# High and low parts of the stationary operands stored side by side, and the weights of conv2 moved by 64 bytes

## The chip, the cores and the metric

The kernel runs on one core of a Trainium2 chip. The metric is the time of one execution on the device in microseconds (us). Three runs of the kernel before gave 189.14, 190.01 and 190.16 us, so the median is 190.01 us.

## What is computed

One layer of a vision tower in float32, for a batch of 4 with 512 tokens and 256 channels. Cut to what matters:

```python
h = einsum('bhid,oi,od->bho', x, weighted_sum, weight)      # x is (4, 512, 256, 4)
h = h + attn(layernorm(h))                                  # linear attention, then an MLP:
#   hdd = gelu(einsum('bnc,hc->bnh', xn2, conv1_w) + conv1_b)   (256 -> 512)
#   x   = x + gamma * (einsum('bnh,ch->bnc', hdd, conv2_w) + conv2_b)   (512 -> 256)
h = h + ffn(layernorm(h))                                   # a 256 x 256 matrix from the Fourier side
```

## The kernel before

One core does everything. A product in float32 is made of three matmuls in `float32r`: every operand is split into a high part (rounded to `float32r`) and a low part (the rest), and `split_mm` (lines 292 to 296) adds high x high, low x high and high x low in one PSUM bank. Of the three, the first and third load the same high part as the stationary operand and the second loads the low part; the moving operand is the high part twice and then the low part.

```python
nc.tensor.matmul(bank_ap, w_hi, m_hi_, start=first, stop=False)
nc.tensor.matmul(bank_ap, w_lo, m_hi_, start=False, stop=False)
return nc.tensor.matmul(bank_ap, w_hi, m_lo_, start=False, stop=last)
```

The arguments named `w_hi`, `w_lo` are the stationary ones (128 columns, read by a weight load, LDWEIGHTS), those named `m_hi_`, `m_lo_` the moving ones. The profile names a matmul's inputs moving first: `ps<-wtok_hi,xhi_ring` has `wtok_hi` moving and `xhi_ring` stationary.

Three buffers of 128 partitions x 16 KB each matter here. `x_ring` holds x as it lands, four slots of 1024 columns; `xhi_ring` and `xlo_ring` hold its high and low parts. Later the same memory holds the gelu values: `g` in `x_ring`, and `ghi` and `glo` as views of `xhi_ring` and `xlo_ring`, two batches of four slices of 512 columns.

The stages, in TensorE's order (written out by hand, lines 567 to 660):

- Token mixing of the first batch (`first_tok_mix`, lines 317, 324, 328, 96 matmuls) and of the other three (`tok_mix` through `split_mm`, lines 294 to 296, 4 tiles of 24 matmuls for each batch). The stationary operand is a slice of `xhi_ring` or `xlo_ring`, the moving one 256 columns of `wtok_hi` or `wtok_lo`.
- q, k and v (`qkv`, lines 436, 438, 440 with 512 moving columns, and lines 294 to 296 with 256), the small products of the linear attention, and `attention`.
- `conv1` (512 moving columns of `xn_hi`, `xn_lo`), gelu, `conv2` (stationary a slice of `ghi` or `glo`, 256 moving columns of `c2_hi` or `c2_lo`, 12 matmuls for each of 16 tiles), and `ffn` (stationary `xn_hi`, `xn_lo`, 256 moving columns of `m_hi`, `m_lo`). Transposes (line 355) stand between.

ScalarE makes each high part by a copy (`copy`, line 666, called by `x_split`, `first_x_split`, `lead_x_split` and `gelu_hi`). VectorE makes each low part by a subtraction of the high part (`first_x_lo_split`, line 1058; `x_lo_split`, line 1063; `gelu_lo`, line 1244). TensorE waits for each by a semaphore. Nothing else writes the two rings, and GpSimd and the DMA queues never touch them.

Tensors lie in a partition in the order in which they are made. Two unused tensors of `HALF_LINE` = 16 floats (64 bytes), `half_line_w` and `half_line_qkv`, push what follows by 64 bytes. Taken modulo 128 bytes, the rings, `xn_hi` and `xn_lo` start at 0 in the kernel before, and `wtok_hi`, `wtok_lo`, `qkv_hi`, `qkv_lo`, `c1_hi`, `c1_lo`, `c2_hi`, `c2_lo`, `m_hi` and `m_lo` at 64.

## Time and profile before

| | |
|---|---|
| median of three runs | 190.01 us |
| the profiled execution, its own time | 189.53 us |
| its span, from the first to the last instruction | 187.8 us |
| TensorE matmuls busy | 182.3 us, 97% |
| VectorE, ScalarE, GpSimd busy | 141.2, 114.8, 31.8 us |
| granted TensorE clock | 1.00 in the whole span, the higher of its two levels (2.4 GHz) |

A matmul's recorded duration includes its way through the array, and the next one starts long before that. So the measure of TensorE's speed is the distance from one matmul's start to the next one's, called pitch below. The span begins after some launch work, and the execution's own time is 1.7 us longer than the span.

### The profile page before, as it was taken

To read this page: it belongs to the slowest core of one execution; us is meant where nothing else is said; L and a number is where in the kernel's file an instruction comes from. 1 tells how busy PE (TensorE), PEld (TensorE's weight loads), DVE (VectorE), ACT (ScalarE), POOL (GpSimd) and SP (SyncE) were. 2 spreads that over 40 slices of the span, in tenths; PEclk is the share of its full clock that TensorE was granted. 3 is DMA by queue.
4 is the path that set the end of the run, shared out by engine and by line. 5 is a ranking of instruction groups with operands and counts; after the bars stand their busy time and mean duration, and the time that the engine had idled before them with its cause. 6 is when DMAs were issued, how large, how long until landed. Compare 5 with 4: busy or idle time off the path is not lost.

```text
span 187.8 us, 3490 instructions
## 1 busy us (share of the span) xinstructions
PE 182.3 (97%) x1344; PEld 171.8 (91%) x1344; DVE 141.2 (75%) x279; ACT 114.8 (61%) x225; POOL 31.8 (17%) x35
## 2 busy tenths in 40 slices
PE   7799999999999999999999999999999999999994
PEld 7689999999999898899998999888998899999993
DVE  2539965969698546893981996999874995898985
ACT  3348749886563896582287378999796633622220
POOL 3054050130610300000002000200130200020571
PEclk9999999999999999999999999999999999999999
DMA  4994879837200000000000000000000001101105
GB/s 148 346 390 132 305 277 360 278 120 256 83 0 3 0 0 0 3 0 0 0 3 0 0 0 5 2 0 0 3 0 0 3 0 56 56 3 47 65 5 223
DMA packets 5488, 14.91 MB, mean 79 GB/s; under 512 B 736, under 2 KB 1376, under 8 KB 5472
## 3 DMA queue, kind: packets, MB, share of 16 engines
q1 hardware_dynamic: 5472, 14.69, 21.6%
q8 instruction: 11, 0.18, 0.4%
q14 instruction: 5, 0.04, 0.1%
HBM read 12.59 MB, written 2.10 MB: 78 GB/s over the span
## 4 chain that ended last, share of the span: by engine, by line
PE 90%; DMA 3%; SPq 2%; DVE 1%; ACT 1%; POOL 1%; issue 0%; POOLq 0%
PE ps L294 20%; PE ps L295 20%; PE ps L296 20%; PE ps L355 7%; PE ps L436 4%; PE ps L440 4%; PE ps L438 4%; PE ps L462 4%; DMA v<-lead 3%; PE ps L501 2%; PE ps L328 2%; PE ps L317 2%; SPq L252 2%; PE ps L324 2%; PE ps L412 1%; DVE xn_lo L1238 1%
## 5 line engine op out<-in xcount | busy, mean ns | idle before, releaser
L666 ACT ACTIVATE xhi_ring<-x_ring 128x512 fp32r<-128x512 f32 (+2 forms) x37 | 27.5, 755 | 5.8 <-DMA x_ring<-lead 3.5
L294 PE MATMUL ps<-wtok_hi,xhi_ring 128*128 128x256 f32 x96 | 27.0, 282 | 0.0
L296 PE MATMUL ps<-wtok_lo,xhi_ring 128*128 128x256 f32 x96 | 26.8, 280 | 0.0
L295 PE MATMUL ps<-wtok_hi,xlo_ring 128*128 128x256 f32 x96 | 26.8, 279 | 0.0
L666 ACT ACTIVATE xn_hi<-ps 128x512 fp32r<-128x512 f32 x24 | 13.1, 594 | 12.2 <-PE ps L355 12.2
L805 ACT ACTIVATE x_ring<-ps,vecs 128x512 f32<-128x512 f32 x16 | 11.0, 685 | 14.2 <-PE ps L296 14.0
L295 PEld LDWEIGHTS ps<-wtok_hi,xlo_ring 128*128 128x128 f32 x96 | 18.0, 188 | 0.0
L294 PEld LDWEIGHTS ps<-wtok_hi,xhi_ring 128*128 128x128 f32 x96 | 18.0, 187 | 0.0
L296 PEld LDWEIGHTS ps<-wtok_lo,xhi_ring 128*128 128x128 f32 x96 | 18.0, 187 | 0.0
L294 PE MATMUL ps<-c_hi,xhi_ring 128*128 128x256 f32 x64 | 17.9, 280 | 0.0
L295 PE MATMUL ps<-c_hi,xlo_ring 128*128 128x256 f32 x64 | 17.7, 277 | 0.0
L296 PE MATMUL ps<-c_lo,xhi_ring 128*128 128x256 f32 x64 | 17.7, 277 | 0.0
L981 POOL TENSOR_TENSOR r<-ss,minus_half 128x4 f32<-128x4 f32 x4 | 4.8, 1196 | 72.5 <-ACT xn L783 50.8
L1063 DVE TENSOR_TENSOR xlo_ring<-x_ring,xhi_ring 128x1024 fp32r<-128x1024 f32 x12 | 14.5, 1220 | 2.7 <-ACT xhi_ring L666 2.6
L1244 DVE TENSOR_TENSOR xlo_ring<-x_ring,xhi_ring 128x512 fp32r<-128x512 f32 x16 | 11.0, 688 | 7.2 <-ACT xhi_ring L666 7.1
L976 POOL TENSOR_TENSOR r<-st,minus_half 128x8 f32<-128x8 f32 x4 | 9.3, 2323 | 34.5 <-DVE st L1110 34.5
L737 ACT ACTIVATE k<-ps 128x256 f32<-128x256 f32 x16 | 6.1, 379 | 14.1 <-PE ps L440 14.1
L294 PE MATMUL ps<-xn_hi,c_hi 128*128 128x512 f32 x32 | 13.3, 417 | 0.2 <-DVE xn_lo L1238 0.2
L436 PE MATMUL ps<-qkv_hi,xn_hi 128*128 128x512 f32 x32 | 13.1, 409 | 0.0
L295 PE MATMUL ps<-xn_hi,c_lo 128*128 128x512 f32 x32 | 12.6, 394 | 0.0
L296 PE MATMUL ps<-xn_lo,c_hi 128*128 128x512 f32 x32 | 12.6, 394 | 0.0
L440 PE MATMUL ps<-qkv_hi,xn_lo 128*128 128x512 f32 x32 | 12.6, 393 | 0.0
(143 smaller groups left out, 538.0 us busy)
## 6 DMA issues: line engine op xcount, KB each, us to landing
x_ring<-x SPq DMA_DIRECT2D x12, 512.0 KB, 4.8
out<-h SPq DMA_DIRECT2D x7, 256.0 KB, 2.0
x_ring<-lead SPq DMA_DIRECT2D x3, 512.0 KB, 7.7
wtok<-conv_w SPq DMA_DIRECT2D x2, 512.0 KB, 3.9
wtok<-qkv_w SPq DMA_DIRECT2D x1, 768.0 KB, 7.5
k<-lead SPq DMA_DIRECT2D x1, 512.0 KB, 4.5
x_ring<-chan SPq DMA_DIRECT2D x1, 512.0 KB, 3.6
v<-lead SPq DMA_DIRECT2D x1, 384.0 KB, 6.3
```

The costliest lines, as they stand in the source:

```text
L294: nc.tensor.matmul(bank_ap, w_hi, m_hi_, start=first, stop=False)
L295: nc.tensor.matmul(bank_ap, w_lo, m_hi_, start=False, stop=False)
L296: return nc.tensor.matmul(bank_ap, w_hi, m_lo_, start=False, stop=last)
L355: mm = nc.tensor.transpose(ps[:, bank, (c * PAIR + t) * P:(c * PAIR + t + 1) * P], tiles[:, PAIR * p + t, c * P:(c + 1) * P], ident[:])
L436: nc.tensor.matmul(ps[:, bank, :], xn_hi[:, b, c, rows], qkv_hi[:, c, C:3 * C], start=(c == 0), stop=False)
L438: nc.tensor.matmul(ps[:, bank, :], xn_hi[:, b, c, rows], qkv_lo[:, c, C:3 * C], start=False, stop=False)
L440: mm = nc.tensor.matmul(ps[:, bank, :], xn_lo[:, b, c, rows], qkv_hi[:, c, C:3 * C], start=False, stop=(c == CH - 1))
L666: nc.scalar.activation(dst, src, ACT.Copy).then_inc(done, 1)
L805: nc.scalar.activation(g[:, j, :], ps[:, CONV1_BANKS[(HT * b + j) % 2], :], ACT.Gelu, bias=vecs[:, V_CONV1B + j:V_CONV1B + j + 1]).then_in ...
L976: nc.gpsimd.tensor_tensor(r1[:, b].rearrange("p n t -> p (n t)"), st1[:].rearrange("p n t -> p (n t)"), minus_half[:], ALU.pow).then_inc(r ...
L1063: nc.vector.tensor_tensor(xlo_ring[:, d, :], x_ring[:, d, :], xhi_ring[:, d, :].bitcast(F32), ALU.subtract).then_inc(xlo_ready, 1)
L1244: nc.vector.tensor_tensor(glo[:, b % 2, j, :], g[:, j, :], ghi[:, b % 2, j, :].bitcast(F32), ALU.subtract).then_inc(gelo_ready, 1)
```

## The change

The two rings become one tensor, `x_parts`, with a last axis of 2: element 0 is the high part and element 1 the low part. `xhi_ring` and `xlo_ring` are now views of it with a step of 8 bytes between neighbouring elements, where they were contiguous. The views `ghi` and `glo` follow. A slice of 128 columns now reaches over 1024 bytes of a partition, where it reached over 512. `x_parts` has the size and the place of the two old tensors, so nothing before or behind it moves.

A third pad of 64 bytes stands ahead of `c2_hi`, and a fourth behind `c2_lo`. Modulo 128 bytes `c2_hi` and `c2_lo` now start at 0, where they started at 64; `m_hi`, `m_lo` and all that follows move by 128 bytes and so keep their place modulo 128. `wtok_hi` and `wtok_lo` stay at 64.

No instruction is added, removed or moved on any engine, no semaphore and no DMA changes. In the changed program the profile's names `xhi_ring` and `xlo_ring` both become `x_parts`, and lines from 137 on move down by one or two.

```diff
         x_ring = sb("x_ring", [P, D, CH * T])
-        xhi_ring = sb("xhi_ring", [P, D, CH * T], F32R)
-        xlo_ring = sb("xlo_ring", [P, D, CH * T], F32R)
+        x_parts = sb("x_parts", [P, D, CH * T, 2], F32R)
+        xhi_ring, xlo_ring = x_parts[:, :, :, 0], x_parts[:, :, :, 1]
         g = x_ring[:, 0:2, :].rearrange("p a n -> p (a n)").rearrange("p (j n) -> p j n", j=HT)
...
         c1_lo = sb("c1_lo", [P, CH, HID], F32R)
+        sb("half_line_c2", [P, HALF_LINE])
         c2_hi = sb("c2_hi", [P, HT, C], F32R)
         c2_lo = sb("c2_lo", [P, HT, C], F32R)
+        sb("half_line_ffn", [P, HALF_LINE])
         m_hi = sb("m_hi", [P, CH, C], F32R)
```

## Rows read from the trace of the kernel before

**Rows 1.** The page: busy time of each engine, and the chain by engine.

```profile
PE 182.3 (97%) x1344; PEld 171.8 (91%) x1344; DVE 141.2 (75%) x279; ACT 114.8 (61%) x225; POOL 31.8 (17%) x35
...
PE 90%; DMA 3%; SPq 2%; DVE 1%; ACT 1%; POOL 1%; issue 0%; POOLq 0%
```

**Rows 2.** Instructions of lines 317 to 328 and 294: count, ns min/median/max, start us.

```profile
L317 PE MATMUL ps<-wtok_hi,xhi_ring x32: 279/279/384, 4.3 to 20.9; 128*128 128x256 f32 x32
...
L294 PEld LDWEIGHTS ps<-wtok_hi,xhi_ring x96: 187/187/190, 21.9 to 58.1; 128*128 128x128 f32 x96
L294 PE MATMUL ps<-wtok_hi,xhi_ring x96: 279/279/365, 22.0 to 58.2; 128*128 128x256 f32 x96
...
L294 PE MATMUL ps<-c_hi,xhi_ring x64: 276/276/367, 132.2 to 178.1; 128*128 128x256 f32 x64
```

**Rows 3.** TensorE in order of time, token mixing: start us, duration us, line, operands.

```profile
36.08 0.28 PE L295 MATMUL ps<-wtok_hi,xlo_ring 128*128 128x256 f32 x1
...
37.49 0.28 PE L295 MATMUL ps<-wtok_hi,xlo_ring 128*128 128x256 f32 x1
```

**Rows 4.** TensorE in order of time: conv2 of one tile, then ffn, then conv1.

```profile
150.49 0.28 PE L294 MATMUL ps<-c_hi,xhi_ring 128*128 128x256 f32 x1
...
150.84 0.28 PE L294 MATMUL ps<-c_hi,xhi_ring 128*128 128x256 f32 x1
...
151.86 0.28 PE L294 MATMUL ps<-m_hi,xn_hi 128*128 128x256 f32 x1
...
153.22 0.39 PE L294 MATMUL ps<-xn_hi,c_hi 128*128 128x512 f32 x1
```

**Rows 5.** TensorE in order of time, ffn near the end, after transposes.

```profile
178.97 0.28 PE L295 MATMUL ps<-m_hi,xn_lo 128*128 128x256 f32 x1
...
180.15 0.28 PE L296 MATMUL ps<-m_lo,xn_hi 128*128 128x256 f32 x1
```

**Rows 6.** The chain in order of time (start us, us, what): eight transposes.

```profile
42.84 0.87 PE ps L355 x8
```

**Rows 7.** Groups by line: count, busy us, mean ns of one, idle before.

```profile
L666 ACT ACTIVATE xhi_ring<-x_ring 128x512 fp32r<-128x512 f32 x23 | 14.2, 629 | 1.4 <-DMA x_ring<-lead 1.0
L666 ACT ACTIVATE xhi_ring<-x_ring 128x1024 fp32r<-128x1024 f32 x12 | 12.5, 1052 | 1.9 <-DMA x_ring<-x 1.0 <-PE ps L296 0.9
...
L1063 DVE TENSOR_TENSOR xlo_ring<-x_ring,xhi_ring 128x1024 fp32r<-128x1024 f32 x12 | 14.5, 1220 | 2.7 <-ACT xhi_ring L666 2.6
L1244 DVE TENSOR_TENSOR xlo_ring<-x_ring,xhi_ring 128x512 fp32r<-128x512 f32 x16 | 11.0, 688 | 7.2 <-ACT xhi_ring L666 7.1
```

**Rows 8.** Busy us of each engine in the stretches of three batches of token mixing.

```profile
19.35:31.28 11.93, 11.93 (x104) 11.93 (x104) 8.08 (x18) 8.52 (x12) 2.56 (x1) 1.00 0.85 315
31.28:43.47 12.19, 12.19 (x108) 12.19 (x106) 10.52 (x20) 9.94 (x15) 2.55 (x1) 1.00 0.67 226
43.47:55.65 12.18, 12.18 (x108) 12.18 (x106) 10.13 (x24) 6.99 (x13) 3.95 (x3) 1.00 0.27 102
```

**Rows 9.** The same view for the stretch of conv1, conv2 and ffn.

```profile
143.00:175.00 32.00, 32.00 (x239) 30.13 (x238) 26.48 (x56) 13.85 (x22) 2.76 (x2) 1.00 0.08 31
```

**Rows 10.** Who waited for whom (us in total, times, longest): TensorE for a ring.

```profile
PE ps L317 <- ACT xhi_ring L666: 1.3, 3, 0.7
```

## The prediction

> **What bounds the kernel now.** I read the page's busy times first, then the chain [rows 1]. TensorE is busy in 182.3 of 187.8 us and makes up 90% of the chain, and the granted clock is full throughout. What the kernel costs is therefore the number of matmuls times their pitch, and an edit that moves no instruction can change the time only through the pitch, or by making VectorE or ScalarE so slow that TensorE has to wait. TensorE waits for a ring 1.3 us in all, three times, near the start [rows 10].
>
> The second view is TensorE in order of time. In token mixing, 12 matmuls of 256 moving columns take 37.49 - 36.08 = 1.41 us, a pitch of 117.5 ns [rows 3]. In conv2, 9 matmuls of the same form take 151.86 - 150.84 = 1.02 us, or 113.3 ns, and the 12 of ffn behind them 153.22 - 151.86 = 1.36 us, also 113.3 ns [rows 4]. Near the end the same ffn, with the same operands, runs 10 matmuls in 180.15 - 178.97 = 1.18 us, 118 ns [rows 5]. So one form of matmul has two levels in this kernel, and the recorded durations show them too: 279 ns median in all 96 high x high matmuls of token mixing, 276 ns in those of conv2 [rows 2]. All of these have the stationary operand at 0 and the moving one at 64 modulo 128 bytes, so it is not the 64-byte place alone that picks the level. Below both lies a third number: eight transposes take 0.87 us, 109 ns each [rows 6], and each of them also loads 128 stationary columns. That many columns can thus be loaded and used within 109 ns. So between 4 and 9 ns of each pitch above it are something else.
>
> What differs between the streams is their speed over the memory. While one matmul reads 256 moving columns (1024 bytes of a partition), the next one's load reads 128 stationary columns: 512 bytes in the kernel before, 1024 bytes with the step of 8 bytes. With the change the two walk at the same speed over the same number of bytes; before, the load walked at half of it. If these nanoseconds come from the two streams meeting in the same part of the memory, a fixed distance between them decides each matmul alike; a changing one gives a meeting now and then.
>
> **Part 1, the loads of token mixing.** Stationary operands from the rings: lines 317, 324 and 328 32 times each, and three times 96 in lines 294 to 296, together 384. All of it is on the chain. No row shows a load with a step between its elements, so I bound its cost from both sides. The lower end is the transposes' pitch: 384 x (117.5 - 109) = 3.3 us less [rows 3, 6]. The upper end within the same kind of effect is one level more, that is 117.5 + 4.2 = 121.7 ns: 384 x 4.2 = 1.6 us more. I take the lower of the two levels that the same form already shows, 113.3 ns, since it is the nearest row in form and duration: 384 x (117.5 - 113.3) = 1.6 us less.
>
> **Part 2, the loads of conv2.** 3 x 64 = 192 matmuls. They already run at 113.3 ns except for the first three of a tile, which take 150.84 - 150.49 = 0.35 us instead of 0.34 [rows 4]. Over 16 tiles that is 0.2 us to gain. The ends: 192 x (113.3 - 109) = 0.8 us less, and two levels up (8.4 ns) 1.6 us more. The shift of `c2_hi` and `c2_lo` by 64 bytes costs nothing in itself. It only changes which half of 128 bytes the moving stream reads, and I give it no term of its own, since the rows show both levels at one and the same place. That m moves by 128 bytes changes nothing for the ffn.
>
> **Part 3, ScalarE and VectorE.** 37 copies write a ring and 36 subtractions read the high part and write the low part, now with steps of 8 bytes. Their cost for one element comes from two sizes: VectorE (1220 - 688) / 512 = 1.04 ns, ScalarE (1052 - 629) / 512 = 0.83 ns [rows 7], about one element per cycle. No row has a long stream with a step. Below, nothing can be gained, since they already take an element per cycle. Above, I take twice the time for each element, 1.06 us more for a subtraction of 1024 columns. I take zero, since four bytes per element and lane are moved either way. The cover of a small rise is large: VectorE is busy 10.52 and 10.13 us of 12.2 us in a batch [rows 8] and 26.48 of 32 us later [rows 9], and no matmul of lines 294 to 296 waits for a ring [rows 10].
>
> What is late next if TensorE gets faster: a batch of 12.19 us becomes 11.8 us, and VectorE's 10.52 us and ScalarE's 9.94 us still fit [rows 8]. For x's own transfers ScalarE waits 1.0 us in all [rows 7]. So the gain in token mixing isn't given back.
>
> **A rule against the change.** A load of 128 columns touches 32 stretches of 16 bytes in the kernel before and 64 with the change. The Trainium skill, page "Advanced Engine Details and Errata", section "SBUF Cachelines", says that SBUF has lines of 16 bytes, that a new line at each access costs, and that two hits on a line are needed to absorb the latency. A step of 8 bytes gives exactly two hits, so by that rule the load and the operations of part 3 stay at full speed and the sum stands; if this load counted as one hit to a line, the sum would be the fifth rival's. No row here shows a step of 8 bytes.
>
> **The sum.** Of the profiled execution's own 189.53 us, 1.6 + 0.2 = 1.8 us go, which leaves 187.7. The median of the runs is 0.5 us above that execution, so I forecast 190.0 - 1.8 = 188.2 us.
>
> **The rivals.**
>
> 1. Gain down to the transposes' level: both streams at one speed never meet, and all 576 matmuls fall to 109 ns. 3.3 + 0.8 = 4.1 us less, 185.9 us. For it: the transposes read four bytes for each stationary and each moving column at the same pace and reach 109 ns [rows 6]. Against it: they read moving columns at half the speed.
>
> 2. Nothing changes: the pitch doesn't depend on how the stationary operand lies, 190.0 us. For it: the two levels in ffn with the same operands [rows 4, 5], which points to how a stretch is entered rather than to addresses. The Trainium skill, page "TensorE: Matmul & The Clock Gate", section "Step-by-step: what each phase is for", has the same result by its rule that TensorE reads moving and stationary operands through two independent ports, so that a load doesn't take bandwidth from the running matmul. The rows agree only in part: a pitch of 117.5 against 113.3 ns for one form is more than two independent ports explain.
>
> 3. Slower, by more meetings: a load that covers 1024 bytes crosses twice as many boundaries, and each can hold up the moving stream. At a fixed distance that is bad, it happens in every matmul. It would lift token mixing by one level (384 x 4.2 = 1.6 us) and conv2 from 113.3 ns by two, to 121.7 (192 x 8.4 = 1.6 us), also because the shift of 64 bytes puts both streams of conv2 at the same place modulo 128: 3.2 us more, 193.2 us. It decides from 0.95 us / 576 = 1.6 ns of pitch on. For it: the extra time of today's pitch has to come from somewhere, and twice the crossings is the plain reading. Against it: only that conv2 is at the low level today with a load of the same tensors.
>
> 4. Slower, by VectorE: at twice the time for each element, four subtractions of 1024 columns put 4.3 us on a batch. 8.08, 10.52 and 10.13 us become 12.3, 14.8 and 14.4 against 11.9, 12.2 and 12.2 us [rows 8], so TensorE waits 0.4 + 2.6 + 2.2 = 5.2 us: 195.2 us. It decides from about 30% more time per element on (1.3 us of the 4.3, which fills the 11.8 us of the second batch).
>
> 5. The load at half speed: 109 ns becomes 218 for all 576 matmuls, 384 x 100.5 + 192 x 104.7 = 58.7 us more, 248.7 us. For it speaks only the doubled reach; it decides as soon as a load takes longer than the 113 to 118 ns that it now has.
>
> **How the numbers follow.** Forecast (about 188.2): 0.36. Rival 1 (185.9): 0.12. Rival 2 (190.0): 0.22. Rival 3 (193.2): 0.20. Rival 4 (195.2): 0.06. Rival 5 (248.7): 0.04. A measurement of this kernel can tell about 0.5%, 0.95 us, from no change. Faster by more than that: 0.36 + 0.12 = 0.48. Within: 0.22. Slower: 0.20 + 0.06 + 0.04 = 0.30. For 8 in 10 the range leaves out rivals 4 and 5 and the tails of 1 and 3. It reaches from 185.2 (rival 1 with the runs' own scatter) to 194.0 (rival 3 with a little of rival 4). The range of the forecast's case alone is 187.2 to 189.0.
>
> **What the changed profile would show.** Right: the matmul rows with `x_parts` at 276 ns instead of 279 in token mixing, 12 matmuls in 1.36 us instead of 1.41, a batch about 0.4 us shorter, the subtractions still at 1220 and 688 ns, the copies at 1052 and 629 ns. Rival 1: 12 matmuls in 1.31 us. Rival 2: the pitches of before in both stretches. Rival 3: 12 matmuls in 1.46 us, and conv2 above 117 ns. Rival 4: waits of TensorE for `x_parts` and longer rows of VectorE. Rival 5: load rows far above 188 ns. The prediction is wrong if the level of token mixing doesn't move although the loads now reach over 1024 bytes, or if it moves up. It is right for a wrong reason if conv2 gains more than token mixing.

## The result, and the profile after

The changed kernel takes 191.18 us (median of 8 runs, 190.98 to 192.35), the kernel before 189.34 us (8 runs on the same chip, 188.74 to 190.16). The ratio is 1.0101, with a 95% interval of 1.0071 to 1.0131. It is slower by about 1%, where 188.2 us and a gain had been forecast. The time lies inside the range of 185.2 to 194.0 us. The forecast had started from a median of three runs, 190.0 us, which is 0.7 us above the median of eight. The profiled execution took 191.03 us, its span 189.3 us.

The page of the changed kernel: busy time of each engine, granted clock in 40 slices, and the chain by engine.

```profile
PE 184.5 (97%) x1344; PEld 174.2 (92%) x1344; DVE 141.4 (75%) x279; ACT 116.6 (62%) x225; POOL 31.8 (17%) x35
...
PEclk9999999999999999999999999999999999999999
...
PE 91%; DMA 3%; SPq 2%; ACT 1%; DVE 1%; POOL 1%; issue 0%; POOLq 0%
```

Against [rows 1] the bound is still TensorE, at the same clock and with the same 1344 matmuls. Its busy time rose by 2.2 us. So what counts is the pitch, in the same stretches as before: TensorE in order of time (start us, duration us, line, operands), first token mixing, then conv2, ffn and conv1 of one tile. The line numbers are two higher than before.

```profile
36.14 0.28 PE L296 MATMUL ps<-wtok_hi,x_parts 128*128 128x256 f32 x1
...
37.58 0.28 PE L296 MATMUL ps<-wtok_hi,x_parts 128*128 128x256 f32 x1
...
151.20 0.28 PE L296 MATMUL ps<-c_hi,x_parts 128*128 128x256 f32 x1
...
152.64 0.29 PE L296 MATMUL ps<-m_hi,xn_hi 128*128 128x256 f32 x1
...
154.04 0.39 PE L296 MATMUL ps<-xn_hi,c_hi 128*128 128x512 f32 x1
```

Twelve matmuls of token mixing take 37.58 - 36.14 = 1.44 us, a pitch of 120 ns, against 117.5 ns in [rows 3]. Twelve of conv2 take 152.64 - 151.20 = 1.44 us, again 120 ns, against 113.3 ns in [rows 4]. The ffn behind it takes 1.40 us, 116.7 ns, against 113.3 ns. No operand of that ffn changed in form or in place modulo 128.

The instructions of line 296: count, ns min/median/max, start us, form.

```profile
L296 PEld LDWEIGHTS ps<-wtok_hi,x_parts x96: 194/198/200, 21.7 to 58.7; 128*128 128x128 f32 x96
L296 PE MATMUL ps<-wtok_hi,x_parts x96: 282/283/372, 21.8 to 58.8; 128*128 128x256 f32 x96
L296 PEld LDWEIGHTS ps<-c_hi,x_parts x64: 194/196/202, 132.4 to 179.4; 128*128 128x128 f32 x64
L296 PE MATMUL ps<-c_hi,x_parts x64: 278/282/377, 132.6 to 179.5; 128*128 128x256 f32 x64
```

The loads are the new thing: 198 ns instead of 187 [rows 2], while the matmuls went from 279 to 283 and from 276 to 282 ns.

The groups of ScalarE and VectorE: count, busy us, mean ns of one, idle before.

```profile
L668 ACT ACTIVATE x_parts<-x_ring 128x1024 fp32r<-128x1024 f32 x12 | 13.6, 1151 | 2.5 <-DMA x_ring<-x 1.7 <-PE ps L298 0.7
...
L1065 DVE TENSOR_TENSOR x_parts<-x_ring,x_parts 128x1024 fp32r<-128x1024 f32 x12 | 14.5, 1222 | 3.4 <-ACT x_parts L668 3.4
```

ScalarE's copies of 1024 columns grew by 9% (1052 to 1151 ns), VectorE's subtractions by 2 ns (1220 to 1222) [rows 7]. TensorE's wait for a ring did not grow: 1.3 us in three times before [rows 10], 0.6 us in one after.

```profile
PE ps L319 <- ACT x_parts L668: 0.6, 1, 0.6
```

**Where the time went.** Adding the distances from each matmul's start to the next one's by stretch, over the whole trace, gives the account below. The first 24 matmuls of token mixing are left out in both kernels, since their start varies with the first transfers.

| stretch, matmuls | before, us | after, us | difference |
|---|---|---|---|
| token mixing, 360 | 43.02 | 43.90 | +0.88 |
| conv2, 192 | 22.55 | 23.47 | +0.92 |
| ffn, 95 | 11.15 | 11.31 | +0.16 |
| attention (g with qz), 96 | 11.46 | 11.29 | -0.17 |
| q, 256 columns, 96 | 12.41 | 12.35 | -0.06 |

These sum to 1.73 us. From the first counted matmul to the end the changed kernel takes 1.76 us more. It reached that matmul 0.3 us earlier (12.87 against 13.17 us), so the two spans differ by 1.5 us. The loss lies in the two stretches that the change touches, 1.80 us together, and a few tenths moved in stretches that it leaves alone. In token mixing the mean of the distances below 140 ns rose from 117.8 to 120.7 ns, which is 1.0 us for 360 matmuls. Fewer long distances (waits and entries into a stretch: five instead of eight) gave the rest back.

### The profile page after: what moved, and what is told of

It reads as the page before. It is cut to its first block, busy times and chain, and to the rows that moved or that the text cites. A ratio compares the mean times of both kernels' runs of the same rounds, so it can differ in the third digit from the quotient of the medians.

```text
span 189.3 us, 3490 instructions
## 1 busy us (share of the span) xinstructions
PE 184.5 (97%) x1344; PEld 174.2 (92%) x1344; DVE 141.4 (75%) x279; ACT 116.6 (62%) x225; POOL 31.8 (17%) x35
## 4 chain that ended last, share of the span: by engine, by line
PE 91%; DMA 3%; SPq 2%; ACT 1%; DVE 1%; POOL 1%; issue 0%; POOLq 0%
PE ps L296 20%; PE ps L298 20%; PE ps L297 20%; PE ps L357 7%; PE ps L438 4%; PE ps L442 4%; PE ps L440 4%; PE ps L464 4%; DMA v<-lead 3%; PE ps L503 2%; PE ps L319 2%; PE ps L330 2%; SPq L254 2%; PE ps L326 2%; PE ps L414 1%; DVE xn_lo L1240 1%
## 5 line engine op out<-in xcount | busy, mean ns | idle before, releaser
L668 ACT ACTIVATE x_parts<-x_ring 128x512 fp32r<-128x512 f32 (+2 forms) x37 | 29.6, 818 | 6.4 <-DMA x_ring<-lead 3.5
L296 PE MATMUL ps<-wtok_hi,x_parts 128*128 128x256 f32 x96 | 27.5, 286 | 0.0
L297 PE MATMUL ps<-wtok_hi,x_parts 128*128 128x256 f32 x96 | 27.2, 284 | 0.0
L298 PE MATMUL ps<-wtok_lo,x_parts 128*128 128x256 f32 x96 | 27.2, 284 | 0.0
L298 PEld LDWEIGHTS ps<-wtok_lo,x_parts 128*128 128x128 f32 x96 | 19.0, 198 | 0.0
L297 PEld LDWEIGHTS ps<-wtok_hi,x_parts 128*128 128x128 f32 x96 | 19.0, 198 | 0.0
L296 PEld LDWEIGHTS ps<-wtok_hi,x_parts 128*128 128x128 f32 x96 | 19.0, 198 | 0.0
L296 PE MATMUL ps<-c_hi,x_parts 128*128 128x256 f32 x64 | 18.2, 285 | 0.0
L297 PE MATMUL ps<-c_hi,x_parts 128*128 128x256 f32 x64 | 18.1, 283 | 0.0
L298 PE MATMUL ps<-c_lo,x_parts 128*128 128x256 f32 x64 | 18.1, 283 | 0.0
L1065 DVE TENSOR_TENSOR x_parts<-x_ring,x_parts 128x1024 fp32r<-128x1024 f32 x12 | 14.5, 1222 | 3.4 <-ACT x_parts L668 3.4
L1246 DVE TENSOR_TENSOR x_parts<-x_ring,x_parts 128x512 fp32r<-128x512 f32 x16 | 11.0, 690 | 7.8 <-ACT x_parts L668 7.7
L296 PEld LDWEIGHTS ps<-c_hi,x_parts 128*128 128x128 f32 x64 | 12.5, 196 | 0.5
L297 PEld LDWEIGHTS ps<-c_hi,x_parts 128*128 128x128 f32 x64 | 12.5, 196 | 0.3
```

The source lines that it names most:

```text
L668: nc.scalar.activation(dst, src, ACT.Copy).then_inc(done, 1)
L1065: nc.vector.tensor_tensor(xlo_ring[:, d, :], x_ring[:, d, :], xhi_ring[:, d, :].bitcast(F32), ALU.subtract).then_inc(xlo_ready, 1)
L1246: nc.vector.tensor_tensor(glo[:, b % 2, j, :], g[:, j, :], ghi[:, b % 2, j, :].bitcast(F32), ALU.subtract).then_inc(gelo_ready, 1)
```

## The experiments

Two theories stood against each other after the result. **Reach** (theory 1 in the expectations): a stream can walk over the memory only at a certain speed, so a load with a step of 8 bytes becomes as long as the matmul itself. From bench_b on it is sharpened to **lines** (theory 3): the memory hands each stream one stretch of 16 bytes, a line, at a time, and such a load costs 64 lines instead of 32. **Place**, which the expectations call meetings (theory 2): the pitch depends on where the two streams lie modulo 128 bytes, and the shift of `c2` to 0 did the harm. Rival 3's own mechanism is a third: more boundaries crossed for the bytes spanned.

**bench_a: the streams alone.** Loops of matmuls on one load form and one moving form each; `stepped(tile, first, n, step)` takes every step-th element:

```diff
+for i in range(96):  # load contiguous, moving at 64
+    nc.tensor.matmul(ps[:, 0, 0:256], stepped(st, base(i, 1), P, 1), m64[:, 0:256], ...)
+for i in range(96):  # load with a step of 8 bytes, moving at 0
+    nc.tensor.matmul(ps[:, 2, 0:256], stepped(st, base(i, 2), P, 2), m0[:, 0:256], ...)
```

> This kernel leaves the layer out: it runs only streams of matmuls on parts of x, one form after the other (24 to a PSUM group, stationary operand changed at every matmul, twice high and once low as in the kernel), and then single copies of ScalarE and subtractions of VectorE. Theory 1 (reach): a load of 128 columns with a step of 8 bytes takes about 10 ns longer by itself (188 -> 198 ns recorded), since a stream can walk over only some 8.7 to 9 bytes of a partition per ns, and at 256 moving columns the load then sets the pitch. It expects a pitch of 120 ns for step 8 bytes with the moving operand at 64 and at 0 modulo 128 alike, about 117 ns with 64 moving columns against 109 ns for step 4, about 176 ns for a step of 12 bytes, 235 ns for 16 bytes, and no change at 512 moving columns with a step of 8 bytes (229 ns). At a step of 32 bytes it is 235 ns if lines of 16 bytes count and 470 ns if bytes do. Theory 2 (meetings): the longer load is a collision with the moving stream. It expects the pitches at 64 and at 0 to differ by 4 ns or more for the step of 8 bytes, and 109 ns with 64 moving columns, where the moving stream is over after a quarter of the load. ScalarE's copies with a written step of 8 bytes: 1150 against 1050 ns by theory 1, 1050 by theory 2 (TensorE is idle then). VectorE at 0.96 elements per ns walks 7.7 bytes per ns and stays at 1220 ns by theory 1; at 16 bytes both engines slow down clearly.

TensorE in order of time, one row for each loop: start us, duration us, line, operands, count. L116 is the step of 8 bytes with the moving operand at 0, L118 the contiguous load with it at 0, L120 contiguous at 32.

```profile
42.08 11.68 PE L116 MATMUL ps<-m,st 128*128 128x256 f32 x96
53.59 11.68 PE L118 MATMUL ps<-m,st 128*128 128x256 f32 x96
65.11 11.48 PE L120 MATMUL ps<-m,st 128*128 128x256 f32 x96
76.42 15.31 PE L122 MATMUL ps<-m,st 128*128 128x64 f32 x96
```

From one row's start to the next, over 96 matmuls: the step at 0 (53.59 - 42.08) / 96 = 119.9 ns, contiguous at 0 120.0 ns, contiguous at 32 (76.42 - 65.11) / 96 = 117.8 ns. Both causes exist, then, and they don't add up: either alone gives 120 ns. A stepped load with the moving operand at 64 gave 120 ns too (median), the contiguous one there 118. The clock fell to 0.50, the lower of the two levels, after the first 51 matmuls of the first loop with 64 columns (L122). Those 51, at 1.00, had a pitch of 111.6 ns with a contiguous load. The stepped loads that were to be compared with it at 64 columns all ran at 0.50, so that comparison is missing. With 512 columns, at 1.00 again, the step of 8 bytes gave 233.3 ns, the same as the contiguous load (233 ns, median).

Two loops at 0.50 still tell lines from bytes: loads with a step of 16 bytes (L128) and of 32 bytes (L130), each with 64 moving columns. Both touch 128 lines, over 2048 and 4096 bytes.

```profile
122.27 11.37 PE L128 MATMUL ps<-m,st 128*128 128x64 f32 x48
133.45 11.61 PE L130 MATMUL ps<-m,st 128*128 128x64 f32 x48
```

Twice the reach costs 2% more time, so a load pays for lines and not for bytes.

The same kernel timed ScalarE and VectorE on 1024 columns. Groups: count, busy us, mean ns. L67, L70 and L73 are ScalarE's writes with steps of 4, 8 and 16 bytes; L86, L89 and L92 are VectorE's.

```profile
L73 ACT ACTIVATE a_out<-src 128x1024 fp32r<-128x1024 f32 x6 | 12.0, 2004 | 0.2
...
L70 ACT ACTIVATE a_out<-src 128x1024 fp32r<-128x1024 f32 x6 | 6.7, 1115 | 0.2
L67 ACT ACTIVATE a_out<-src 128x1024 fp32r<-128x1024 f32 x6 | 6.3, 1056 | 200.3 <-PE ps L144 200.1
...
L92 DVE TENSOR_TENSOR d_out<-src 128x1024 fp32r<-128x1024 f32 x6 | 11.8, 1974 | 0.2
L89 DVE TENSOR_TENSOR d_out<-src 128x1024 fp32r<-128x1024 f32 x6 | 7.4, 1226 | 0.2
...
L86 DVE TENSOR_TENSOR d_out<-src 128x1024 fp32r<-128x1024 f32 x6 | 7.4, 1225 | 262.7 <-ACT a_out L79 262.5
```

Steps of 8 bytes cost ScalarE 59 ns and VectorE nothing (1 ns); steps of 16 bytes cost both about 750 to 950 ns.

**step_only: the step without the pads.**

```diff
-        xhi_ring = sb("xhi_ring", [P, D, CH * T], F32R)
-        xlo_ring = sb("xlo_ring", [P, D, CH * T], F32R)
+        x_parts = sb("x_parts", [P, D, CH * T, 2], F32R)
+        xhi_ring, xlo_ring = x_parts[:, :, :, 0], x_parts[:, :, :, 1]
```

> The changed kernel without the two pads of 64 bytes around the weights of conv2: only the step of 8 bytes. Theory 1 (reach): pitch 120 ns in token mixing and in conv2, the same time as the changed kernel, ratio to before about 1.010. Theory 2 (meetings): the shift of conv2's weights is what lifts conv2 from 113 to 120 ns; without it conv2 is at 113 to 115 ns and the ratio is about 1.004.

**c2_only: the pads without the step.**

```diff
+        sb("half_line_c2", [P, HALF_LINE])
         c2_hi = sb("c2_hi", [P, HT, C], F32R)
         c2_lo = sb("c2_lo", [P, HT, C], F32R)
+        sb("half_line_ffn", [P, HALF_LINE])
```

> The kernel before with the two pads alone, no step. Theory 1 (reach): loads stay at 188 ns, conv2 at 113 ns, ratio 1.000. Theory 2 (meetings): both streams of conv2 at the same place modulo 128 bytes, conv2 at 117 to 120 ns and 0.8 to 1.3 us more, ratio 1.004 to 1.007.

**tok_step: the step in the rings of x alone**, the gelu halves contiguous.

```diff
-        ghi = xhi_ring[:, :, :].rearrange("p a n -> p (a n)").rearrange(...)
+        parts_flat = x_parts[:].rearrange("p a n k -> p (a n k)")
+        ghi = parts_flat[:, 0:D * CH * T].rearrange("p (r j n) -> p r j n", r=2, j=HT)
```

> The step of 8 bytes in token mixing alone: the gelu halves lie contiguous in the same memory and conv2's weights stay where they were. Theory 1 (reach): token mixing at 120 ns (384 x 2.7 = 1.0 us more), conv2's loads at 188 ns and its pitch near 113 ns, ratio about 1.005. Theory 2 (meetings) expects the same of token mixing, so this run does not tell the two apart there; it tells how the 1.8 us split between the stages.

**gelu_step: the step in the gelu halves alone**, the rings of x contiguous, `c2` left at 64. It completes the four.

```diff
+        xhi_ring = parts_flat[:, 0:D * CH * T].rearrange("p (a n) -> p a n", a=D)
+        ghi_flat = x_parts[:, :, :, 0]
```

> The step of 8 bytes in the gelu halves alone: token mixing reads contiguous halves of the same memory, and conv2's weights stay at 64 modulo 128. Theories 1 and 3: token mixing at 118 ns with loads of 188 ns, conv2 at 120 to 121 ns, 192 x 6.5 = 1.2 us more, ratio about 1.006. A theory of meetings that depends on the 64 bytes alone expects conv2 to stay at 113 ns and the ratio at 1.000.

The four, with the sums of the trace worked out as above:

| kernel | ratio (95%) | token mixing | conv2 | ffn |
|---|---|---|---|---|
| before | 1 | 43.02 | 22.55 | 11.15 |
| changed | 1.0101 (1.0071 to 1.0131) | 43.90 | 23.47 | 11.31 |
| step_only | 1.0118 (1.0083 to 1.0152) | 43.90 | 23.52 | 11.35 |
| c2_only | 1.0038 (1.0013 to 1.0062) | 43.02 | 23.39 | 11.06 |
| tok_step | 1.0044 (1.0024 to 1.0064) | 43.80 | 22.55 | 11.15 |
| gelu_step | 1.0094 (1.0056 to 1.0131) | 42.52 | 23.53 | 11.35 |

TensorE in order of time, twelve matmuls of conv2 to the first of ffn, in c2_only (above) and in tok_step (below):

```profile
149.87 0.28 PE L296 MATMUL ps<-c_hi,xhi_ring 128*128 128x256 f32 x1
...
151.30 0.28 PE L296 MATMUL ps<-m_hi,xn_hi 128*128 128x256 f32 x1
```

```profile
152.14 0.28 PE L295 MATMUL ps<-c_hi,x_parts 128*128 128x256 f32 x1
...
153.51 0.28 PE L295 MATMUL ps<-m_hi,xn_hi 128*128 128x256 f32 x1
```

With the pads and no step, conv2 takes 1.43 us for twelve. With neither (tok_step has no pads, and a contiguous load in conv2), 1.37 us. In the whole stretch the step alone costs conv2 1.0 us, the pads alone 0.84 us, and both together 0.92 us. Each of them suffices to bring conv2 from 113 to 120 ns. That the two don't add up is what a bound does, and it agrees with the streams measured alone. Token mixing has the same 0.8 to 0.9 us in every kernel whose rings of x are stepped, and its mean pitch (distances below 140 ns) is 120.0 to 120.7 ns there, against 116.4 to 117.8 ns in those with contiguous rings. So the whole loss is the step's; the pads add nothing on top of it and would have cost 0.4% by themselves.

Four things do not fit as neatly. c2_only went against the reach theory, which had put it at 1.000. gelu_step was slower than expected (1.0094 instead of about 1.006), and its trace accounts for only 0.8 us from the first counted matmul on, against 1.8 us by the ratio; it has four runs. And the trace of step_only holds 0.6 us in the transposes of xn that the changed kernel's has not, a wait that is taken up under tok112. ffn, whose own operands the step does not touch, rose from 11.15 to 11.35 us in step_only and gelu_step, the kernels in which conv2 ahead of it is stepped and nothing else moved.

**bench_b: lines or bytes spanned.** The load now has steps of 4, 8, 12 and 16 bytes (32, 64, 96 and 128 lines over 512 to 2048 bytes). The moving operand is also read in groups of 4 elements out of 8 (64 lines over 2048 bytes) and of 2 out of 4 (128 lines over the same bytes). The place of the moving operand is stepped by 16 bytes, each behind 512-column matmuls and behind fp32 ones.

```diff
+for i in range(48):  # 96 lines
+    nc.tensor.matmul(..., stepped(st, base(i, 3), P, 3), m64[:, 0:256], ...)
+for i in range(48):  # 64 lines over 2048 bytes
+    nc.tensor.matmul(..., stepped(st, base(i, 1), P, 1), grouped(m64, 0, 256, 4, 8), ...)
```

> The layer is left out again: streams of 48 matmuls, each behind six matmuls of 512 moving columns (the first eight and the last eight streams) or behind those and two float32 matmuls (the middle eight). Two questions. First, the place: eight places of the moving operand modulo 128 bytes, 16 apart, with contiguous loads at 0. If the place decides the level, the pitch is the same in both series and changes with the place, 120 ns at 0 and 118 or 113 ns elsewhere; if the entry decides, the series differ and the places do not. Second, what a stream pays for. Theory 3 (lines): any stream, of a load, of the moving operand or of ScalarE and VectorE, fetches at most one line of 16 bytes in about 1.77 ns (0.564 lines per ns, from the earlier streams: moving step 8 bytes 128 lines in 228 ns, ScalarE step 16 bytes 1024 lines in about 1800 ns), and a load adds about 6.7 ns to its own stream before the next matmul starts. It expects for loads with steps of 8, 12 and 16 bytes 64, 96 and 128 lines, pitches of 120, 177 and 234 ns; with 512 moving columns and a step of 12 bytes no change (233 ns). Moving columns in groups of four, every second line left out: 64 lines, so 113 to 118 ns although they span 2048 bytes; in groups of two: 128 lines, 228 ns. A theory of reach in bytes expects 228 ns for both. ScalarE: write steps of 8 and 12 bytes 1115 and about 1560 ns, groups of four no rise (1056 ns), groups of two 1115 ns. VectorE at a step of 12 bytes about 1520 ns.

The same view, TensorE in order of time. L198, L202 and L206 are loads with steps of 8, 12 and 16 bytes, L210 and L214 moving operands in groups of 4 and of 2; L130 and L172 are one contiguous form with the moving operand at 64, behind 512-column matmuls and behind fp32 matmuls; L194 is that form again behind 512-column matmuls, its moving operand 4096 bytes further on and so at 64 as well, the same tensor that L198 to L214 read. L218 and L222 have 512 moving columns, with a load step of 12 bytes and contiguous.

```profile
49.78 5.60 PE L130 MATMUL ps<-m,st 128*128 128x256 f32 x48
55.22 1.53 PE L132 MATMUL ps<-m,st 128*128 128x512 f32 x6
...
107.91 5.90 PE L172 MATMUL ps<-m,st 128*128 128x256 f32 x48
...
137.47 5.82 PE L194 MATMUL ps<-m,st 128*128 128x256 f32 x48
...
144.51 5.92 PE L198 MATMUL ps<-m,st 128*128 128x256 f32 x48
150.27 1.54 PE L200 MATMUL ps<-m,st 128*128 128x512 f32 x6
151.65 8.43 PE L202 MATMUL ps<-m,st 128*128 128x256 f32 x48
159.91 1.54 PE L204 MATMUL ps<-m,st 128*128 128x512 f32 x6
161.29 11.25 PE L206 MATMUL ps<-m,st 128*128 128x256 f32 x48
172.38 1.55 PE L208 MATMUL ps<-m,st 128*128 128x512 f32 x6
173.76 5.91 PE L210 MATMUL ps<-m,st 128*128 128x256 f32 x48
179.51 1.55 PE L212 MATMUL ps<-m,st 128*128 128x512 f32 x6
180.90 11.06 PE L214 MATMUL ps<-m,st 128*128 128x256 f32 x48
191.78 1.56 PE L216 MATMUL ps<-m,st 128*128 128x512 f32 x6
193.17 11.46 PE L218 MATMUL ps<-m,st 128*128 128x512 f32 x48
...
205.87 11.36 PE L222 MATMUL ps<-m,st 128*128 128x512 f32 x48
```

Start of the next row minus start of the row, over 48:

| what is stepped | lines | pitch, ns | ns for one line |
|---|---|---|---|
| nothing, behind 512 columns (L130) | moving 64 | 5.44 us / 48 = 113.3 | 1.77 |
| nothing, behind 512 columns, moving tensor of the rows below (L194) | moving 64 | 5.65 / 48 = 117.7 | 1.84 |
| load, 8 bytes (L198) | load 64 | 5.76 / 48 = 120.0 | 1.88 |
| load, 12 bytes (L202) | load 96 | 8.26 / 48 = 172.1 | 1.79 |
| load, 16 bytes (L206) | load 128 | 11.09 / 48 = 231.0 | 1.80 |
| moving, groups of 4 (L210) | moving 64 | 5.75 / 48 = 119.8 | 1.87 |
| moving, groups of 2 (L214) | moving 128 | 10.88 / 48 = 226.7 | 1.77 |

The first distance of each row still belongs to what stands ahead; without it the steps of 12 and 16 bytes have 173.3 and 233.3 ns. L194's end is taken from the start of L196, 143.12 us. The last two rows reach over the same 2048 bytes, and one takes nearly twice the time of the other. So the moving stream, too, pays for the 16-byte lines it touches and not for the bytes spanned, and rival 3's meetings by boundary crossed are out. Behind a longer matmul a stepped load all but hides: at 12 bytes, 48 matmuls of 512 columns take 11.46 us against 11.36 (2 ns each), where 256 columns took 8.43 against 5.82. The load acts as a bound of its own beside the moving stream, and not as a cost on top of it. ScalarE and VectorE follow the same number. Groups, mean ns of one: ScalarE's writes with a step of 12 bytes (L76) and in groups of 4 (L82), VectorE's with 12 bytes (L95). With 4 and 8 bytes they took what they took in bench_a.

```profile
L76 ACT ACTIVATE a_out<-src 128x1024 fp32r<-128x1024 f32 x6 | 9.3, 1552 | 0.2
...
L82 ACT ACTIVATE a_out<-src 128x1024 fp32r<-128x1024 f32 x6 | 6.3, 1056 | 0.2
```

```profile
L95 DVE TENSOR_TENSOR d_out<-src 128x1024 fp32r<-128x1024 f32 x6 | 9.2, 1525 | 0.2
```

From 8 to 12 bytes ScalarE touches 256 more lines and takes 437 ns more, 1.71 ns a line; from 12 to 16 bytes (2004 ns in bench_a) 452 ns, 1.77 ns. VectorE from 12 to 16 bytes: 449 ns, 1.75 ns. In groups of 4 elements ScalarE skips half the lines and loses nothing. At 8 bytes its two elements of a line take 2 x 0.83 = 1.66 ns [rows 7], just under a line's 1.77, and it slows down. VectorE's two take 2 x 1.04 = 2.08 ns, just over, and it doesn't. In the kernel the slowdown is larger, 99 ns instead of 59, which these runs don't explain.

**before_again: the kernel before, unchanged,** to see whether the levels come back.

> The kernel before, once more, for a second profile. If the two levels of 113 and 118 ns in stretches that no edit touches (q, attention, ffn) are set by addresses, this profile has each stretch at the level of the first. If they are set by how a stretch is entered, some stretches sit at the other level. All theories expect loads at 188 ns and conv2 not above 118 ns.

It took 189.91 us, and each stretch was at its level of before: without the distances above 140 ns, q at 117.8, attention at 116.7 and conv2 at 114.7 ns in the mean. Conv2, ffn and attention agree within 0.01 us, q within 0.02. In these two executions the levels belong to the program and are no scatter. Token mixing has the same pitch (117.8 ns) but 42.74 us instead of 43.02, by waits in its first batch; a difference of that size in its sum says nothing.

**bench_c: finer places.** The same loops with the moving operand at steps of 4 bytes, and 512 columns at steps of 16.

```diff
+for i in range(48):  # moving at 4
+    nc.tensor.matmul(..., stepped(st, base(i, 1), P, 1), m0[:, 1:257], ...)
```

> The layer is left out: streams of matmuls, each behind six of 512 moving columns, with the moving operand at finer places modulo 128 bytes (contiguous loads at 0), then 512 moving columns at eight places, then loads with a step of 8 bytes at three places. Theory 3 (lines): with the step of 8 bytes the load's 64 lines set the pitch, so it is 120 ns at 16, 64 and 112 alike, although contiguous loads gave 115, 113 and 113 ns there. A theory in which the place decides for stepped loads too expects less than 118 ns at 112. For contiguous loads the floor should be 64 lines x 1.77 = 113.3 ns at 256 columns and 226.7 ns at 512, reached at some places, with 120 ns near 0, where both streams walk in step.

The mean pitch with 256 contiguous columns, in ns, from the starts in the traces of bench_b (every 16 bytes) and bench_c, without the first eight matmuls of a row:

| place | 0 | 4 | 8 | 16 | 32 | 48 | 64 | 80 | 96 | 104 | 112 | 116 | 124 |
|---|---|---|---|---|---|---|---|---|---|---|---|---|---|
| pitch | 119.9 | 122.9 | 116.6 | 116.6 or 113.3 | 116.7 | 118.4 | 113.3 or 117.8 | 119.9 or 118.4 | 119.9 | 119.9 | 113.7 | 121.7 | 117.8 |

At 16, 64 and 80 two levels came up, and the pair at 64, 113.3 and 117.8 ns, is the one on which the prediction rested. What ran ahead does not settle which. At 64, 113.3 ns came behind 512 columns (L130) and 117.8 behind fp32 (L172), but also 117.8 behind 512 columns when the moving operand lay 4096 bytes further on and wrote another PSUM bank (L194). At 16, one form behind the same fp32 matmuls had 113.3 ns in bench_b (above) and 116.7 in bench_c (below):

```profile
85.69 5.70 PE L154 MATMUL ps<-m,st 128*128 128x256 f32 x48
```

```profile
182.95 5.85 PE L208 MATMUL ps<-m,st 128*128 128x256 f32 x48
```

At 112 it was 113.7 ns from both. With 512 columns it lay between 226.7 ns (at 0) and 233.3 ns (at 32 and 96). With the load stepped by 8 bytes it was 118.3, 121.7 and 120.2 ns at 16, 64 and 112, where 120 had been expected at all three: the place still moves it by a nanosecond or two, but never near 113. In all these streams the load lay at 0 and only the moving operand's place was varied.

**pad128: a pad of 128 bytes alone,** which changes no place modulo 128.

```diff
         c2_lo = sb("c2_lo", [P, HT, C], F32R)
+        sb("line_ffn", [P, 2 * HALF_LINE])
```

> The kernel before with 128 unused bytes ahead of m_hi: conv2's weights stay at 64 modulo 128, and all that lies behind them moves by 128 bytes as in the changed kernel. In the changed kernel the untouched matmuls of q and of the attention ran at 113 to 114 ns instead of 118. If that comes from what was moved by 128 bytes (the identity of the transposes, g_hi), this kernel shows it too, with conv2 at 113 ns: 0.3 to 0.6 us less, ratio 0.997 to 0.998. If it comes from the step or from conv2's place, it shows nothing: ratio 1.000.

The kernel's time stayed (1.0003, see the table below), but the levels moved. Attention fell from 11.46 to 11.29 us, a mean pitch of 114.8 instead of 116.7 ns, and it has these 11.29 us in the changed kernel and in c2_only too, which also have everything behind `c2` 128 bytes further on. So the 0.17 us that the changed kernel gained there come from that shift, although it keeps every place modulo 128. ffn rose by 0.08 us. The place modulo 128 is therefore not all of an address that counts.

**tok16 and tok112: the weights of token mixing at other places.** Contiguous rings, `wtok` at 16 and at 112 modulo 128 instead of 64. tok16 has an offset of 4 elements instead of 28.

```diff
-        sb("half_line_w", [P, HALF_LINE])
-        wtok_hi = sb("wtok_hi", [P, D, CH * C], F32R)
+        wtok_parts = sb("wtok_parts", [P, 4144], F32R)
+        wtok_hi = wtok_parts[:, 28:28 + D * CH * C].rearrange("p (d n) -> p d n", d=D)
```

> The kernel before with wtok_hi and wtok_lo at 16 instead of 64 modulo 128 bytes, nothing else moved. The single streams had 116.6 ns there behind 512-column matmuls and 113.3 ns behind float32 ones, against 113.3 and 117.8 at 64. If place and entry decide, token mixing, which is entered from float32 matmuls or a wait, goes from 118 to 113-115 ns: 384 x 3 to 4.5 = 1.2 to 1.7 us less, ratio 0.991 to 0.994. If the entry alone decides: ratio 1.000.

> The kernel before with wtok_hi and wtok_lo at 112 instead of 64 modulo 128 bytes; what lies behind them moves by 128. The single streams had 113.7 ns at 112 behind both entries. If place decides: token mixing at 114 ns, 384 x 4 = 1.5 us less, and 0.3 to 0.6 us more of gain if pad128's shift is worth something; ratio 0.989 to 0.992. If the entry alone decides: ratio 0.998 to 1.000.

**places and places_b: every moving weight at the place that was fast alone.** On top of tok112, `c1` goes to 0, `g` to 96, `c2` and `m` to 112.

```diff
+        sb("pad_c1", [P, 16])
+        sb("pad_c2", [P, 28])
```

> All contiguous as in the kernel before; only the places of the moving operands modulo 128 bytes change, each against its own stationary operand: tok 112 behind the rings (64 before), conv2 and ffn 112 (64 before), attention 112 (g at 96, qz at 112; 92 before), conv1's c1 at 0 (64 before). Q and k stay at 64. If the relative place sets the pitch of each stretch by itself, as in the streams measured alone (112: 113.7 and 113.8 ns whichever stretch comes ahead; 512 columns at 0: 226.7 ns against 228.9 at 64): token mixing 360 x (118 - 113.7) = 1.5 us less than before, conv2 at 113.7 as before (22.6 us in place of the 23.1 that it took when token mixing alone was moved to 112), ffn 113.7, attention 11.0 instead of 11.5, conv1 0 to 0.6 us less; together 2 to 3 us less, a ratio of 0.984 to 0.990. If the level of the stretches is a matter of how each is entered, and what one gains the next gives back (as with token mixing alone at 112: 42.9 to 41.4 us there, but 0.6 more in conv2, 0.6 in the transposes, 0.2 in ffn), conv2 and ffn stay near 118 and the ratio is 0.997 to 1.003.

In that kernel `c2` and `m` lay at 0 and not at 112, since each tensor's size is rounded up to 32 bytes when tensors are laid one behind the other. For the same reason `g` was at 0 there, as it is before, and not at 96. And token mixing in tok112 took 42.66 us, not the 41.4 that this expectation names. The next kernel cuts `c2` and `m` out of one tensor:

```diff
-        c2_hi = sb("c2_hi", [P, HT, C], F32R)
+        late_parts = sb("late_parts", [P, 3104], F32R)
+        c2_hi = late_parts[:, 28:1052].rearrange("p (h n) -> p h n", h=HT)
+        sb("pad_g", [P, 24])
```

> The run before this one (places) put c2 and m at 0 modulo 128 and not at 112, since a tensor's size is rounded up to 32 bytes when tensors are laid one behind the other; its conv2 and ffn ran at 120 ns, as the streams measured alone do at 0, its token mixing at 113. Here c2_hi, c2_lo, m_hi and m_lo are slices of one tensor, so that they start at 112, and g starts at 96, which is 112 against qz. If the relative place sets the pitch: conv2 192 x (120 - 113.7) = 1.2 us less than in places (22.2 to 22.6 us), ffn 96 x 6.3 = 0.6 us less (10.9 to 11.1 us), attention 0.3 to 0.6 us less than 11.5 us, token mixing and conv1 as in places; 185.9 to 186.6 us of span and a ratio of 0.987 to 0.995. If the levels are a matter of how a stretch is entered, or if what one stretch gains comes back as a loss in another, conv2 and ffn stay at 118 ns and the ratio is 0.997 to 1.003.

| kernel | ratio (95%) | token mixing | conv2 | ffn | attention | transposes of xn |
|---|---|---|---|---|---|---|
| before | 1 | 43.02 | 22.55 | 11.15 | 11.46 | 4.83 |
| pad128 | 1.0003 (0.9978 to 1.0029) | 43.02 | 22.55 | 11.23 | 11.29 | 4.90 |
| tok16 | 1.0001 (0.9973 to 1.0029) | 43.13 | 22.61 | 11.15 | 11.72 | 4.99 |
| tok112 | 1.0034 (1.0008 to 1.0059) | 42.66 | 23.12 | 11.36 | 11.75 | 5.44 |
| places | 1.0025 (1.0009 to 1.0041) | 41.94 | 23.41 | 11.55 | 11.64 | 4.83 |
| places_b | 1.0001 (0.9980 to 1.0022) | 42.15 | 23.00 | 11.32 | 11.61 | 5.20 |

Twelve matmuls of token mixing in tok112, and twelve of conv2 in places_b, in order of time:

```profile
35.90 0.28 PE L294 MATMUL ps<-wtok_parts,xhi_ring 128*128 128x256 f32 x1
...
37.26 0.28 PE L294 MATMUL ps<-wtok_parts,xhi_ring 128*128 128x256 f32 x1
```

```profile
150.49 0.28 PE L299 MATMUL ps<-late_parts,xhi_ring 128*128 128x256 f32 x1
...
151.89 0.28 PE L299 MATMUL ps<-late_parts,xn_hi 128*128 128x256 f32 x1
```

tok16 missed: its token mixing stayed at 118.1 ns (43.13 us), though the streams alone had 116.6 or 113.3 at that place. Its attention, whose moving operand `g` had not moved and whose loads lay at 16 instead of 64, rose from 116.7 to 119.5 ns. So the load's place counts as well.

In tok112 token mixing did fall to 1.36 us for twelve, 113.3 ns, the pitch that the prediction had looked for. It took a shift of the weights by 48 bytes and no stepped load. Without the distances above 140 ns, which are waits and entries into a stretch, its mean pitch went from 117.8 to 114.2 ns, 350 x 3.6 = 1.3 us less. Yet the sum of the stretch fell by 0.36 us only, and the transposes of xn rose by 0.6. The waits of TensorE in tok112 (us in all, times, longest) have two rows that the kernel before has not:

```profile
PE ps L355 <- ACT xn L706: 0.7, 2, 0.3
...
PE ps L412 <- DVE xn_lo L1122: 0.2, 1, 0.2
```

The second fits the faster stretch: at 58.1 us one distance is 503 ns, places_b has 484 and places 297 ns there, and the kernel before none. The first doesn't. step_only, whose token mixing is slower than before, has the same wait (0.3 us), and places, as fast as tok112, has none. What tok112 and step_only share stands on ScalarE 8 us earlier: it waited 2.1 and 2.2 us for a transfer of x, and that delay reaches xn (tok112 above, step_only below; the kernel before started this copy at 20.98 us).

```profile
22.05 1.06 ACT L666 ACTIVATE xhi_ring<-x_ring 128x1024 fp32r<-128x1024 f32 x1 [2.11 <-DMA x_ring<-x]
```

```profile
22.32 1.15 ACT L666 ACTIVATE x_parts<-x_ring 128x1024 fp32r<-128x1024 f32 x1 [2.19 <-DMA x_ring<-x]
```

The profiled execution of tok112 (190.63 us) is the slowest of its twelve, and the late transfer may be a part of that; whether its other executions have it isn't shown. What the faster stretch gave away for certain is the later wait, and the time in conv2, whose operands lie modulo 128 bytes as in the kernel before and which yet rose by 0.57 us, to 117 to 118 ns. In places_b conv2 lies at 112 itself and takes 1.40 us for twelve, 116.7 ns, and not 113.7. So no kernel became faster. With 256 moving columns place 0 was slow in every run that had both operands there (119 to 120 ns in conv2 of c2_only and of places, and 120 in the streams alone). Beyond that the relative place does not settle the level by itself, and what token mixing gained, later waits and other stretches gave back. The second theory in the expectation of places_b came nearer, and no rule for the level comes out of these runs.

## Why the prediction was wrong

**The bound** held: TensorE is the chain, at the same clock, and the time moved only through its pitch. Neither VectorE nor ScalarE made it wait.

**Part 1 failed, and it decided the sign.** The step that failed is the value taken for the stepped load of token mixing: "I take the lower of the two levels", 1.6 us less. Measured, token mixing took 0.88 us more over 360 of its matmuls, a pitch of 120 instead of 117.5 ns. The premise was that two streams at one speed over the memory disturb each other less. What the runs showed is that the load needs time of its own: with 64 lines it holds the pitch at about 120 ns (1.88 ns a line), just above either level of the matmul. With 32 lines it lies just below them. In the kernel before, 16 matmuls with contiguous loads and only 129 moving columns (line 462) take 1.78 us on the chain, 111 ns each, and the streams alone had 111.6 ns at 64 columns. Both are taken here for the load's own time, since the moving stream is so much shorter. So the load was never far from being the bound, and the step needed to add only a few per cent to make it one. The lower bound from the transposes misled: their 109 ns came from loads of 32 lines, whose rows are also shorter than those of the rings (140 ns against 187), so it was no bound for 64 lines. The upper bound, one level more (121.7 ns), contained the answer. A load at half speed (rival 5) comes only at 16 bytes: 231 ns.

**Part 2 failed in sign too.** conv2 was to take 0.2 us less and took 0.92 more. The same 120 ns apply, and since conv2 stood at 113.3 ns the step costs more there for each matmul (+4.8 ns over 192) than in token mixing. The statement that the shift of `c2` needs no term of its own was also wrong, as c2_only showed: 0.84 us in conv2 with contiguous loads. It was hidden only because the stepped load is as slow. And the move of m by 128 bytes does change something: 0.08 us in ffn and 0.17 us the other way in attention, as pad128 showed.

**Part 3** was right about VectorE (+2 ns) and wrong about ScalarE, +99 ns on a copy of 1024 columns. The cover held: ScalarE's busy time rose by 1.8 us, and TensorE waited no longer for a ring.

**Full speed or half speed.** ScalarE's copy went from 1056 to 1115 ns at two elements to a line, and VectorE's subtraction stayed at 1225. The page "Advanced Engine Details and Errata" of the Trainium skill, section "SBUF Cachelines", asks for two hits on a line to absorb the latency. The trace agrees for VectorE, but not for ScalarE, and not for the load, 187 to 198 ns. The prediction had set full speed against half speed. The truth was between, a few per cent, and a few per cent was all that separated the load from being the bound.

**The rivals.** Rival 3 had the direction and the two stretches: 3.2 us more, 193.2 us. It had conv2 hit harder for each matmul, and both operands of conv2 at one place as a cause. Its price was nearly twice too high (+0.88 and +0.92 measured, +1.6 and +1.6 forecast), and its mechanism, crossings, fell with bench_b. It was near for another reason than its own. Its mechanism of place, at 0, did show, but not on top of the step. Rival 2 was held up by its two levels of ffn, and those are real, but what it read from them, that the entry picks the level, is not shown: bench_b has 117.8 ns behind the same 512-column matmuls that 113.3 ns came behind. The page "TensorE: Matmul & The Clock Gate", section "Step-by-step: what each phase is for", in the Trainium skill, tells of two independent ports. Here the pitch of one form went from 113.3 to 122.9 ns with the place of the moving operand alone, and attention's rose by 2.9 ns in tok16 with the place of its loads, so the measurement speaks against it.

**Why no larger loss:** the pitch was already 117.5 ns in token mixing, and a bound of 120 adds only 2.5. With a step of 12 bytes the same 552 matmuls would have stood at about 173 ns, an estimate from L202.

**What would be late next** was answered too easily: "the gain in token mixing isn't given back". In the three kernels that had that gain, TensorE reached xn's low part 0.2 to 0.4 us before it was ready, at the end of token mixing. The three full batches fit, as the prediction said.

**What stays open.** What sets 113 or 118 ns for the contiguous form in a stretch of this kernel is not settled. It is neither the place modulo 128 alone nor what ran just ahead alone, and it is no scatter of executions. A shift by 128 bytes changed it in attention, 4096 bytes and another PSUM bank went with it in the streams (these two were not told apart), and stretches changed level when only others had been edited. Nor is it shown why 64 lines of load cost 120.0 ns (118.3 to 121.7 by place) while 64 lines of moving columns can run at 113.3, or why ScalarE loses more in the kernel than alone.

## What to carry to other kernels

Count the 16-byte stretches that each operand of a matmul touches, the stationary one too: with 256 moving columns a contiguous load of 128 columns is just below the bound (111 to 112 ns against 113), at 8 bytes it is just above it, at 12 and 16 bytes well above, and 512 moving columns all but hide it up to 12 bytes. Two tensors that have to be interleaved would go in groups of four fp32 elements, which fill a line: ScalarE wrote such groups at full speed, and as a moving operand they cost 2 ns (119.8 against 117.7). A load from such groups, and a kernel laid out so, were not run. A limit that a cheap neighbouring row "shows" holds only for the same number of lines; the transposes here had half as many.

A gain in one stretch has to be checked in the others, since in all three versions whose token mixing became faster (tok112, places, places_b) as much or more was lost again, in waits and in other stretches' pitch.

## What the runs showed that was not expected

- One stream fetches a 16-byte line in about 1.77 ns at best, for TensorE's moving operand (113.3 ns for 64 lines, 226.7 for 128), and in 1.71 to 1.78 ns for ScalarE and VectorE.
- With both operands at the same place modulo 128 bytes a pitch of 120.0 ns came for 256 columns, with 4 bytes between them 122.9 ns, and at 112 it was 113.7 ns. The load's row was 192 ns instead of 188 at the same place.
- The same form at the same place modulo 128 bytes has two stable pitches, 113.3 and 117.8 ns (L130 against L172 and L194), and a shift by 128 bytes moved attention from 116.7 to 114.8 ns.
- With a load of 128 contiguous fp32 columns the pitch is 111.6 ns even when only 64 columns move, and a load step of 32 bytes costs hardly more than one of 16 (L130 and L128 of bench_a).
- A shift of `wtok` by 48 bytes took 3.6 ns from each matmul of token mixing (1.3 us), and the kernel became 0.3% slower.
- In bench_a the streams of 64 and 128 columns, but for the first 51 matmuls, ran at a granted clock of 0.50, 213.3 ns of pitch with contiguous loads and with steps of 8 and 12 bytes alike, and 232.9 ns at 16 bytes: the line count bounds there too, only later.
